# A gated cross-attention block: weight rounding moved to VectorE, new PSUM banks for keys and values, a division shared by two engines

## The diff under test

Five things are moved. The rounding of the first two weights, two copies by ScalarE (to 16-bit integers and back), becomes one VectorE instruction that adds and subtracts 1.5 * 2^23. The probabilities are transposed into banks 7 and 5 instead of 4 and 5, and the values go to bank 4 instead of 7, so that the transposes now wait for the keys' low part, the probability-value product waits for the values' copy, and the value projection no longer waits for the keys. Of the second tile's division GpSimd keeps heads 0 and 1, and VectorE takes heads 2 and 3. On ScalarE the copy of the keys moves behind all exponentials; on VectorE the low part of the keys moves behind that of the queries, and the low part of the inputs ahead of the second row maxima. The weight work of GpSimd and VectorE is put at other places of steps 4 to 6.

```diff
--- before.py
+++ after.py
@@ -36,6 +36,7 @@
 W_MAX = 2.0 ** 3 - 1.0
 TINY = 1e-12
 SIG_STEPS = 65536.0
+TO_INTEGER = 1.5 * 2.0 ** 23
 WARM_START, WARM_FIRST, WARM_LAST, WARM_XQ, WARM_GATE = 34, 8, 12, 24, 14
 BUSY_UP, BUSY_GATED, BUSY_PRODUCT, BUSY_TILE, BUSY_DOWN = 10, 8, 52, 9, 12
 SIGN_BIT, ONE16 = -0x8000, 0x3C00
@@ -183,8 +184,9 @@
         y_ps = [a[:, :, :].rearrange("p (t h) m -> p t (h m)", t=TT)[:, :, 0:D] for a in s_ps] + [a[:, :, 0:D] for a in pair]
         bank = [s_ps[k // 2][:, 2 * (k % 2):2 * (k % 2) + 2, :].rearrange("p h m -> p (h m)") for k in range(4)] \
             + [a[:, j, :] for a in pair for j in range(2)]
-        pt_ps = bank[4:6]
+        pt_ps = bank[7:4:-2]
         pv_ps = bank[4]
+        v_ps = bank[4]
         slot = bank[6:8]
         q_ps = bank[5]
         red_ps = bank[7]
@@ -195,7 +197,7 @@
             consts0 consts tanh_done minus_one_done eps_done var_done rstd_done shift_done mask_ready wq_hi wkv_hi wo_hi wq_lo wk_lo wv_lo wo_lo
             xn_ready lnT_hi lnT_done ctxT_hi ctxT_done qT_hi qT_done kT_hi kT_done v_done outT_hi outT_done
             tx_ready q_ready k_ready v_ready s_ready pt_ready pv_ready y_ready
-            smax_done neg_max_done exp_done inv_sum_done norm_done ptA_done ptD_done x1_done
+            smax_done neg_max_done exp_done inv_sum_done norm_done norm_half ptA_done ptD_done x1_done
             stats2_done aggr2_done var2_done rstd2_done minus2_done minus_done shift2_done aggr_done xn2_done xmax_done
             w_max_done w_scaled w_relative w_prod w_int_done w_rounded w_rel w16_hi w16_lo wT_ready wTA_done diag_done rowd_ready rowd_done dve_step
             xq_int xq_hi xq16_done xqt_ready xqtA_done xqtD_done
@@ -315,8 +317,9 @@
 
                 for qt in range(TT):
                     pool.wait_ge(s["inv_sum_done"], TT * t + qt + 1)
-                    pool.tensor_tensor(prob[:, qt, :, :], prob[:, qt, :, :],
-                                       inv_sum[:, qt * H:(qt + 1) * H].unsqueeze(2).to_broadcast([P, H, M]), ALU.mult) \
+                    n = H // 2 if qt else H
+                    pool.tensor_tensor(prob[:, qt, 0:n, :], prob[:, qt, 0:n, :],
+                                       inv_sum[:, qt * H:qt * H + n].unsqueeze(2).to_broadcast([P, n, M]), ALU.mult) \
                         .then_inc(s["norm_done"], 1)
 
             def inverse_root2(i, b):
@@ -365,22 +368,14 @@
 
             divide(0)
             low_of("wo_hi", 1, wo_sb, wo, slice(0, D), "wo_lo")
+            context_low(2)
             mask_numbers(slice(2, B))
-            context_low(2)
             divide(1)
             inverse_root(LN_PARTS[3], 4)
             for u in range(3, B + 1):
                 inverse_root2((u - 3) // 2, (u - 3) % 2)
                 if u < B:
                     context_low(u)
-                if u == 5:
-                    weight_product(1)
-                if u == 6:
-                    weight_relative(0)
-                if u == 7:
-                    weight_high(1)
-                if u < B:
-                    divide(u - 1)
                 if u == 4:
                     relative_scales(slice(0, 2), 2 * FT, GB, slice(0, 2 * FT))
                     weight_product(0)
@@ -390,6 +385,14 @@
                     weight_low(0)
                 if u == 7:
                     weight_relative(1)
+                if u < B:
+                    divide(u - 1)
+                if u == 4:
+                    weight_product(1)
+                if u == 5:
+                    weight_relative(0)
+                if u == 6:
+                    weight_high(1)
                 if u == B:
                     weight_low(1)
             inverse_root2((B - 2) // 2, 0)
@@ -524,13 +527,9 @@
 
                 for f in between[2:3]:
                     f()
-                if project and score:
-                    exponentials(1, range(H // 2))
-                    keys()
-                    exponentials(1, range(H // 2, H))
-                elif score:
+                if score:
                     exponentials(1)
-                elif project:
+                if project:
                     keys()
                 if attend and normalise:
                     norm2(u - 1, 1 - first)
@@ -538,7 +537,7 @@
                     if u + 1 < B:
                         norm(u + 1)
                     at_least(act, "v_ready", u + 1)
-                    act.activation(flat(v_sb[first]), slot[1] if u else bank[4], ACT.Copy).then_inc(s["v_done"], 1)
+                    act.activation(flat(v_sb[first]), v_ps, ACT.Copy).then_inc(s["v_done"], 1)
 
             def weight_round(m):
 
@@ -549,7 +548,7 @@
 
             def weight_rounded(m):
                 act.wait_ge(s["tanh_done"], 1)
-                act.wait_ge(s["w_int_done"], m + 1)
+                act.wait_ge(s["w_int_done"], 1)
                 act.activation(w_nat[:, bass.ds(m, 1), :, :].rearrange("p o n k -> p (o n) k"), w_int[:, :, :], ACT.Copy) \
                     .then_inc(s["w_rounded"], 1)
 
@@ -572,8 +571,7 @@
             step(2, 0, True, True, True, normalise=False)
             step(3, 1, True, True, True)
             for u in range(4, B):
-                m = u - 5
-                step(u, u % 2, True, True, True, (lambda: weight_rounded(m), lambda: weight_round(m)) if m in (0, 1) else ())
+                step(u, u % 2, True, True, True)
 
             step(B, 0, False, True, True, normalise=False)
 
@@ -718,13 +716,17 @@
                 def probabilities(h):
 
 
-                    if h == 1:
+                    if h == 0:
+                        at_least(pe, "kT_done", u if project else B)
+                    elif h == 1:
                         at_least(pe, "qT_done", u if project else B)
                     elif h >= 2:
                         at_least(pe, "ptA_done", 3 * (u - 2) + h - 1)
                     for qt in range(TT):
                         if h == 0:
                             at_least(pe, "norm_done", TT * (u - 2) + qt + 1)
+                            if qt:
+                                at_least(pe, "norm_half", u - 1)
                         for kt in range(KT):
                             mm = pe.transpose(pt_ps[h % 2][:, kt * S + qt * P:kt * S + (qt + 1) * P], prob[:, qt, place(h), kt * P:(kt + 1) * P], ident[:, :])
                     mm.then_inc(s["pt_ready"], 1)
@@ -772,6 +774,7 @@
                 if attend:
                     at_least(pe, "ptA_done", 3 * (u - 1))
                     at_least(pe, "ptD_done", u - 1)
+                    at_least(pe, "v_done", u)
                     for hp in range(H // 2):
                         for kt in range(KT):
                             for a in range(2):
@@ -783,8 +786,6 @@
                     at_least(pe, "ctxT_done", u + 1)
                     if isinstance(u, int) and u == 1:
                         pe.wait_ge(s["kT_done"], 1)
-                    else:
-                        at_least(pe, "v_done", u)
                     if isinstance(u, int):
                         pe.wait_ge(s["wk_lo"], 1)
                     for ot in range(CT):
@@ -813,10 +814,10 @@
                     first = isinstance(u, int) and u == 0
                     if first:
                         pe.wait_ge(s["wv_lo"], 1)
-                    else:
-                        at_least(pe, "kT_done", u + 1)
+                    elif not attend:
+                        pe.wait_ge(s["v_done"], 1)
                     for tt in range(KT):
-                        mm = passes((bank[4] if first else slot[1])[:, tt * D:(tt + 1) * D], [(ctxT[e][:, ct, tt * P:(tt + 1) * P], wkv[f][:, ct, D:2 * D])
+                        mm = passes(v_ps[:, tt * D:(tt + 1) * D], [(ctxT[e][:, ct, tt * P:(tt + 1) * P], wkv[f][:, ct, D:2 * D])
                                                                       for ct in range(CT) for e, f in PASSES])
                     mm.then_inc(s["v_ready"], 1)
 
@@ -1115,6 +1116,11 @@
                         at_least(dve, "inv_sum_done", TT * (u - 1) + qt + 1)
                         dve.tensor_tensor(prob[:, qt, :, :], prob[:, qt, :, :], inv_sum[:, cols].unsqueeze(2).to_broadcast([P, H, M]), ALU.mult) \
                             .then_inc(s["norm_done"], 1)
+                    elif qt:
+                        at_least(dve, "inv_sum_done", TT * u)
+                        dve.tensor_tensor(prob[:, qt, H // 2:H, :], prob[:, qt, H // 2:H, :],
+                                          inv_sum[:, qt * H + H // 2:(qt + 1) * H].unsqueeze(2).to_broadcast([P, H // 2, M]), ALU.mult) \
+                            .then_inc(s["norm_half"], 1)
 
                 if attend:
                     at_least(dve, "pt_ready", H * (u - 1))
@@ -1125,9 +1131,11 @@
                 place_for("maxima")
                 if project and not score:
                     low_part(ctxT, flat(ctx_sb[0]), "ctxT", 1)
+                if project and attend:
+                    low_part(lnT, slot[0], "lnT", u + 1)
```

(17 more changed lines are left out.)

## The computation

```python
def attention(x, context, mask, Wq, Wkv, Wo):        # x, context: (8, 256, 256)
    q = heads(x @ Wq); k, v = heads(context @ Wkv)   # 4 heads of 64
    attn = where(mask, q @ k.T * 64 ** -0.5, -inf)
    return merge(softmax(attn) @ v) @ Wo

def lpbq_dequant(w):                                 # each of w_gate, w_up, w_down (768 x 256)
    wb = w.reshape(O, I // 32, 32)
    s = maximum(max(abs(wb), -1) / 7, 1e-12)
    return (clip(round(wb / s), -8, 7) * s).reshape(O, I)

x = x + tanh(g_xattn) * attention(layernorm(x), ctx, mask, Wq, Wkv, Wo)
x = x + tanh(g_ffn) * feed_forward(layernorm(x))     # act_qdq to 16 bits between the products
```

## Baseline

| what | before |
|---|---|
| median of 3 runs | 263.95 us |
| the profiled execution | 265.13 us, span 263.3 us |
| busy: TensorE, VectorE, ScalarE, GpSimd | 237.5 us (90%), 216.5 (82%), 199.2 (76%), 126.8 (48%) |
| share of the chain that ended last: TensorE, ScalarE, VectorE, GpSimd | 35%, 20%, 19%, 5% |
| one division of a tile by GpSimd (L318), 128x1024 | 1.894 us, 14 of them |
| one exponential (L511), 128x256 | 0.500 us, 64 of them |

### Its profile

One profiled execution on the slowest core, in us unless ns is written; L12 is line 12 of the kernel. 1 busy time (PEld: TensorE's weight loads), 2 busy tenths in 40 slices (PEclk: granted clock), 3 DMA queues, 4 the chain that ended last, 5 costly groups with the idle time before them and its releaser, 6 DMA issues.

```text
span 263.3 us, 5048 instructions
## 1 busy us (share of the span) xinstructions
PE 237.5 (90%) x1801; PEld 167.4 (64%) x1801; DVE 216.5 (82%) x483; ACT 199.2 (76%) x354; POOL 126.8 (48%) x118
## 2 busy tenths in 40 slices
PE   5879899999889999796999999999986997999994
PEld 5868698888778887675554554433432442578884
DVE  2989899989597878887965474699999899999984
ACT  3486777888999883985467547999999996688740
POOL 3559584539898999220402910999601800001221
PEclk9999999999999999999999999999997799999999
DMA  7988101010100000006000000000000995001466
GB/s 233 270 280 288 51 2 42 0 41 1 40 0 1 0 0 0 4 0 238 4 0 0 2 0 0 1 0 0 0 2 1 178 200 99 2 0 20 67 90 146
DMA packets 10722, 15.18 MB, mean 58 GB/s; under 512 B 976, under 2 KB 6608, under 8 KB 10704
## 3 DMA queue, kind: packets, MB, share of 16 engines
q1 hardware_dynamic: 7856, 9.44, 10.9%
q0 software_dynamic: 2304, 4.72, 10.9%
q10 hardware_dynamic: 544, 0.79, 0.8%
HBM read 8.13 MB, written 3.67 MB: 45 GB/s over the span
## 4 chain that ended last, share of the span: by engine, by line
PE 35%; ACT 20%; DVE 19%; issue 9%; SPq 6%; POOL 5%; DMA 4%; ACTq 1%; DVEq 0%; POOLq 0%
PE s_ps L709 16%; PE pair L709 10%; ACT prob L511 9%; SPq L229 4%; DVE g_sb L1369 4%; DMA ctx_sb<-in_ctx 4%; POOL prob L318 4%; ACT u_sb L634 2%; DVE prob L1102 2%; PE pair L729 2%; ACT uq L640 1%; ACT uq L639 1%; PE pair L704 1%; PE pair L933 1%; ACT w_nat L553 1%
## 5 line engine op out<-in xcount | busy, mean ns | idle before, releaser
L709 PE MATMUL s_ps<-xqT,w_in 128*128 128x512 f16 (+1 forms) x240 | 54.2, 379 | 1.5 <-ACT u_sb L634 1.4
L709 PEld LDWEIGHTS s_ps<-xqT,w_in 128*128 128x128 f16 (+1 forms) x240 | 22.9, 98 | 29.5 <-issue 3.6
L511 ACT ACTIVATE prob<-prob,neg_max 128x256 f32<-128x256 f32 x64 | 31.8, 500 | 8.4 <-DVE neg_max L1108 8.4
L318 POOL TENSOR_TENSOR prob<-prob,inv_sum 128x1024 f32<-128x1024 f32 x14 | 26.5, 1894 | 15.4 <-DVE inv_sum L1113 15.4
L704 PE MATMUL pair<-wdT,ident 128*128 128x512 f16 x108 | 27.2, 409 | 3.0 <-DVE row_max L1369 2.0
L411 POOL TENSOR_SCALAR gq<-g_sb,f_gate,ones 128x1024 int16<-128x1024 f32 x12 | 23.1, 1940 | 13.0 <-DVE f_gate L1300 13.0
L435 POOL DMA_DIRECT2D out_x<-w_in x6 | 5.2, 871 | 42.7 <-DVE w_in L1408 42.7
L1102 DVE CUSTOM_DVE_ANT_0 prob<-s_ps,mask_add 128x256 f32<-128x256 f32 x64 | 23.2, 419 | 0.9 <-PE s_ps L758 0.9
L704 PEld LDWEIGHTS pair<-wdT,ident 128*128 128x128 f16 x108 | 11.0, 104 | 17.7 <-DVE row_max L1369 3.0
L729 PE MATMUL pair<-ident,prob 128*128 128x128 f32 x112 | 16.6, 282 | 2.6 <-POOL prob L318 2.4
L607 ACT ACTIVATE g_sb<-s_ps 128x512 f32<-128x512 f32 x16 | 9.5, 597 | 11.4 <-PE s_ps L709 11.1
(11 more groups left out here) (176 smaller groups left out, 600.4 us busy)
## 6 DMA issues: line engine op xcount, KB each, us to landing
ctx_sb<-in_ctx SPq DMA_DIRECT2D x8, 256.0 KB, 4.5
out_x<-x_all SPq DMA_DIRECT2D x8, 256.0 KB, 2.7
uq<-u_sb POOLq DMA_DIRECT2D x4, 384.0 KB, 10.1
out_x<-w_in POOLq DMA_DIRECT2D x6, 256.0 KB, 3.8
x_all<-in_x SPq DMA_DIRECT2D x1, 1024.0 KB, 12.5
uq<-u_sb POOLq DMA_DIRECT2D x2, 512.0 KB, 5.5
w_nat<-in_L_ffn_w_gate SPq DMA_DIRECT2D x1, 768.0 KB, 15.5
w_nat<-in_L_ffn_w_up SPq DMA_DIRECT2D x1, 768.0 KB, 16.7
```

The source lines that it names most:

```text
L318: pool.tensor_tensor(prob[:, qt, :, :], prob[:, qt, :, :], inv_sum[:, qt * H:(qt + 1) * H].unsqueeze(2).to_broadcast([P, H, M]), ALU.mult) \
L511: last = act.activation(prob[:, qt, h, :], prob[:, qt, h, :], ACT.Exp, bias=neg_max[:, qt, h:h + 1], scale=SCALE, accum_out=psum_row[:, k: ...
L709: mm = pe.matmul(dst, w, r, start=start and n == 0, stop=stop and n == len(pairs) - 1)
```

## Timing with the edit

Slower: a run takes 0.98% more time than it did.

The changed kernel takes 266.75 us (median of 4 runs, 266.35 to 266.99) against 263.92 us (4 runs): ratio 1.0098, 95% interval 1.008 to 1.0117. It is 2.8 us slower.

A forecast was written before the change was run, and what follows sets the result against it. The attention loop was taken as bound by a ring through ScalarE, VectorE and TensorE closing once per batch. Steps of +0.8, +0.8, -0.7, -0.3, +1.0 and +0.3 summed to +1.9 us: 265.9 us, range 263.6 to 267.4.

The forecast's parts named there:

- VectorE's work after the last exponential sets the step: Attention loop: VectorE's tail grows by 1.31 us and starts 0.48 us earlier, +0.83 us in each step it sets.
- The rounding steps fall to about 13.0 us: Two attention-loop steps where ScalarE also rounded weights: 13.69 to about 13.0 us (-0.7), 13.30 to 13.0 (-0.3).
- The step that gets the third weight's scales grows by 1.0 us, the last by 0.3: Attention loop: scales move one step later, +1.0 us there; in the last, transposes wait for keys' low part, +0.3 us.
- Half of GpSimd's division goes away: Attention loop, second tile: half of GpSimd's division is removed; VectorE's half costs about 0.62 us (half of 1.24).
- The rival of the prediction: Attention loop: VectorE's gaps swallow its new work, rounding steps fall to 12.3 us, nothing else grows: 261.6 us; chance faster 0.2.

## Review

### Why the prediction was right, and which of its terms were off

The forecast was a loss of 1.9 us to 265.9 us; the loss was 2.8 us, to 266.75 us (before 263.92, ratio 1.0098, interval 1.008 to 1.0117). **The main cause is VectorE's half of the second tile's division.** With the whole division given back to GpSimd and all else as changed, the kernel took 262.68 us, 4.1 us less and faster than before the change; with the sharing alone put into the kernel before, it took 266.30 us, 2.4 us more. The rest of the change (rounding, banks, keys and the placement of the weight work together) is worth a gain of 1.2 us: 262.68 us against 263.88 in the same comparison.

- *VectorE's work after the last exponential sets the step.* Right. (Times of steps run from the first exponential of one batch to that of the next.) In the chain of waits after, step 3 goes from the last exponential through reciprocal, division (0.69 us), queries (0.61 and 0.69), keys' low part (0.60), residual (0.66) and statistics to the next maxima, without a gap worth naming. Before, the steps from 2 to 3 and 3 to 4 took 12.43 and 12.33 us, after 13.34 and 13.20: +0.91 and +0.87 where +0.83 was forecast. The division's half was put at 0.62 us and took 0.69 in most batches, 0.73 in the mean; the low part of the keys was put at 0.69 and added 0.60 to the chain.
- *The rounding steps fall to about 13.0 us.* Right: 12.85 and 12.84 us, from 13.58 and 13.30. (The forecast started from 13.69 instead of 13.58, as it took a row of the chain that begins 0.11 us after the first exponential of that batch.) The rounding, put at 1.1 us, took 0.95.
- *The step that gets the third weight's scales grows by 1.0 us, the last by 0.3.* Right in direction, mis-sized: +0.64 and +0.42. The first instruction of the scales, 1.16 us in the kernel before, took 0.18 us in its new place. In the last step the transposes waited for the keys' low part as forecast; with the keys put back among the exponentials that step fell from 12.70 to 12.09 us, and the kernel took 265.31 us, 1.4 us less than changed.
- *Half of GpSimd's division goes away.* The step that failed. Of 1.90 us only 0.38 went: GpSimd's half took 1.52 us while VectorE divided its own, and 1.04 us when VectorE's half was left out (that kernel leaves two heads of each second tile undivided; it took 261.03 us). The two halves follow one another for the most part: in all seven batches GpSimd's half ended 0.9 us after the end of VectorE's. The Trainium skill, "SBUF — State Buffer", section "Who interferes with whom", has VectorE and GpSimd share one pair of ports, which an instruction of VectorE with two inputs in SBUF contends for with a GpSimd instruction that reads SBUF, the later one blocking until the first ends. The trace agrees: GpSimd's half was 0.48 us longer beside a VectorE division of 0.69 us, and in the three batches where VectorE's half began while GpSimd was still dividing the first tile, it was VectorE's that took longer, 0.72 to 0.85 us. No gain had been booked for this half, so the sum did not suffer.
- *The step ahead of the first one counted was left out of the sum.* It grew too, and this is most of what the forecast lacks. With the whole division given back to GpSimd it took 12.12 us, in the changed kernel 12.84. In the profiled execution before, the growth is hidden: the exponentials of step 2 started at 29.10 us, held by a context load, although their maxima were done at 28.15; after, they started at 28.78 behind their maxima, 0.6 us later than the maxima of before would have let them. The counted steps grew by 1.65 us, where +1.9 was forecast; with the 0.6 this is 2.3 us. In the profiled execution after, the transposes behind the loop also ran at TensorE's lower clock (granted 0.50, 1.2 GHz, between 123 and 125 us, where it was 1.00 before) and took 0.5 us longer. That is not shown to come from the change: the clock fell there too in the profiled execution of the kernel before with the rounding alone moved, and the run of the changed kernel with a granted clock of 1.000 took 266.35 us, 2.4 us more than the kernel before.
- *The rival of the prediction, rounding steps at 12.3 us and nothing else longer,* failed twice. VectorE had no room for the division. And the rounding moved by itself gave nothing: 263.99 us against 263.88 (ratio 0.9996, interval 0.997 to 1.0023). In that kernel the rounding took 1.93 us because it started while GpSimd's weight product ran and ended 0.8 us after it; in the changed kernel the product ended at 64.42 us, before the rounding began at 65.01, and the rounding takes 0.95. By the same page of the Trainium skill and section, a VectorE operation that uses both port pairs and a GpSimd operation exclude each other, whichever starts first. The two durations of one instruction, 0.95 and 1.93 us, agree, and so does the 0.82 us by which the rounding ended after the product whether it took 1.33 or 1.93 us.

What stays open: the 1.2 us that the change without the shared division gains were not divided between rounding, banks, keys' order and placement. Moved alone, the rounding gained nothing that can be measured; with the whole division on GpSimd and the keys behind the exponentials, its steps took 12.49 us.

### What to carry to other kernels

Before work is shared with a second engine, read which engine the chain goes through at that point. Here the chain of before went through GpSimd's division in the later steps but through VectorE's serial work alone in the first ones, and a half of 0.69 us on VectorE, close behind in all of them, bought only 0.38 us on GpSimd. And an operation split between VectorE and GpSimd need not be done in half the time: here the halves waited for one another. Price them as if they followed one another, and look at what GpSimd is running when a VectorE instruction is to start.

### What the runs showed of the hardware

The recorded duration of an instruction holds its wait for the other engine, so it looks like a slow instruction and not like idle time. VectorE's scaling of 128x48 numbers took 0.18, 0.72 or 1.15 us, depending on the order of work; the rounding of 128x1536 took 0.95, 1.33 or 1.93 us; GpSimd's operation on 128x2 numbers 0.70 or 1.41 us; its division of 128x512 1.04 or 1.52 us. In none of these does the profile show idle time ahead of VectorE's instruction: what gives the wait away is the same shape at two prices, and an end at a fixed distance behind that of the other engine's instruction. The rounding, at 1.33 and at 1.93 us, ended 0.82 us after GpSimd's product; the scaling, at 0.72 and at 1.15 us, 0.04 us after it; GpSimd's half of the division, at 1.49 and at 1.55 us, 0.90 us after VectorE's.
